# Three edits to the ordering of VectorE and GpSimd work in an audio tower kernel

## The chip, the cores and the metric

The kernel runs on 1 core of one Trainium2 chip. The metric is the device time in microseconds (us) of one execution. Engines are named as in the profile: PE is TensorE (matrix products and transposes), DVE is VectorE, ACT is ScalarE, POOL is GpSimd, SP is the engine that here only issues transfers.

## The reference

The input is x with 8 sequences of 750 rows of 256. What is computed, cut to what matters:

```
h = token(x)                 # pairs of rows: convolution of stride 2 as a product, + mean of the pair,
                             # then a norm over 256 with gamma and beta: 8 x 375 tokens of 256
h = h + attn(layernorm(h))   # W_qkv 256 x 3072, 16 heads of 64, causal softmax, W_out 1024 x 256
h = h + ffn(layernorm(h))    # router 256 x 8, top 1; per expert w1 256 x 2048, a * sigmoid(g), w2 1024 x 256
```

## The kernel before

**Phase one** takes the 8 sequences (called batches, b) in turn, from `emit(-1)` (a prologue that makes the tokens of batch 0) over `emit(0)`, a loop over batches 1 to 6 and `emit(7)` to `emit(8)` (a tail). `rels` says which batches a call works on: 0 is the attention of b itself, 1 is the token part of b + 1, -1 is what comes after the attention of b - 1. Every engine runs the same order written out by hand: 8 pairs of heads (p = 0 to 7), each with three places in which the units of `UNITS` stand (products for q, k, v, the convolution, the output projection, transposes, router). **Phase two**, after it, runs 31 slots of 128 tokens through their experts.

In one pair p the DVE runs, in this order (lines 894 to 953): `mask_max` of both heads (six instructions, scale, mask and maximum of the scores, PSUM to SBUF), `aT_lo`, its takes of place 0, `probs_T` of the first head of the pair before (a copy PSUM to SBUF), `divide` of head 2p (a reciprocal and three TENSOR_SCALAR over probs, SBUF to SBUF), then what this case moves, then takes of place 1, `probs_T` of the second head of the pair before, `divide` of head 2p + 1, takes of place 2, and at the pair's end parts of norms and of the routing (`normalise(rowbuf)` in pair 3, `norm_stats`, `choose` in pair 5, `place_rows` in pair 7). `affine_norm` (lines 823 to 834, pair 3) subtracts the mean and multiplies by gamma (three instructions, z), then multiplies by rstd and adds beta (three, h). `normalise(n1, ...)` (pair 5) is the layernorm ahead of q, k, v of the next batch. `place_rows` (lines 852 to 866) is six small instructions; the last makes `pos`, the rows to which POOL scatters rowbuf with three indirect transfers. The takes of `out2` for the next batch write rowbuf again and wait for those transfers (`rows_sent`).

PE's `scores` of a pair (line 1243 on) wait until both copies of both transposed heads before are out of the banks that they write (`probsT_act`, `probsT_dve`) and until the masks of the pair before are done. PE's `transposes` of the first head wait for the first three masks of the current pair. ACT runs, in a pair: `aT_hi`, `exps` of head 2p (which waits for that head's three masks), takes, `probs_T`, `exps` of head 2p + 1, takes, `split(2p)` in pairs 0 to 5, `probs_T` of the second head, takes, `split(2p + 1)`.

The same phase prepares the experts' weights: 12 chunks of 128x512 per batch. SP loads a chunk, ACT's `split` copies it to raw_hi in a rounded type, POOL's `split` (lines 509 to 521) subtracts raw_hi from raw, in place, in one TENSOR_TENSOR, and SP stores both. Before the change each subtraction also waits for a point in the DVE's order: an even chunk k for the first mask of pair k/2 + 1, an odd one for the end of the first head's division in pair (k - 1)/2 + 1. Between chunks 3 and 4 and between 7 and 8, POOL makes rstd with a small pow.

Of the kernel before, what the change touches and what calls it, by code (L numbers as in the profile page):

```python
# [81 lines left out]
def tower(nc, xT, conv_w, conv_b, gamma, beta, w_qkv, w_out, router_w, router_b,  # L82
          w1, b1, w2, b2, out):
    ctx = ExitStack()
    with ctx:  # L85
# [212 lines left out]
        def nth(batch, per, k):  # L298

            return batch * per + (k + 1)  # L300
# [45 lines left out]
        def stand_alone(engine):  # L346


            engine.sem_inc(waits_passed, 1)
# [132 lines left out]
        @block.gpsimd  # L482
        def _(pool):

            pool.memset(ident[:, :], 0.0).then_inc(pool_const, 1)
            pool.memset(mask[:, :], 0.0).then_inc(pool_const, 1)
            pool.memset(tri[:, :], 1.0).then_inc(pool_const, 1)
            pool.iota(iot[:, 0:NT], pattern=[[TP, NT]], base=0, channel_multiplier=1).then_inc(pool_const, 1)
            pool.iota(iot[:, 8:8 + E], pattern=[[-1, E]], base=E, channel_multiplier=0).then_inc(pool_const, 1)
            pool.iota(iot[:, 16:16 + E], pattern=[[STRIDE, E]], base=0, channel_multiplier=0).then_inc(pool_const, 1)  # L490
            pool.iota(iot[:, 32:63], pattern=[[1, 31]], base=0, channel_multiplier=0).then_inc(pool_const, 1)
            pool.wait_ge(pool_const, 7)
            pool.affine_select(out=ident[:, :], in_=ident[:, :], compare_op=ALU.not_equal, fill=1.0,
                               base=0, pattern=[[-1, 128]], channel_multiplier=1).then_inc(pool_const, 1)

            pool.affine_select(out=mask[:, 2 * TP:], in_=mask[:, 2 * TP:], compare_op=ALU.is_ge, fill=MASKED,
                               base=0, pattern=[[-1, TP]], channel_multiplier=1).then_inc(pool_const, 1)

            pool.affine_select(out=tri[:, :], in_=tri[:, :], compare_op=ALU.is_gt, fill=0.0,
                               base=0, pattern=[[1, 128]], channel_multiplier=-1).then_inc(pool_const, 1)  # L500

            def low_half_q(c):

                cols = slice(0, H * HD)
                pool.wait_ge(w_hi_made, 1 + c)
                pool.tensor_tensor(wq_lo[:, c, cols], wq_raw[:, c, cols], wq_hi[:, c, cols].bitcast(F32),
                                   ALU.subtract).then_inc(w_lo_q_made, 1)

            def split(b, ks, rels):

                for k in ks if 0 in rels else ():
                    pool.wait_ge(chunk_hi_made, b * N_CHUNKS + (k + 1))
                    stand_alone(pool)
                    p = k // 2 + 1
                    if k % 2 == 0:
                        pool.wait_ge(masked, nth(b, NT * H, NT * 2 * p))
                    else:
                        pool.wait_ge(probs_ready, nth(b, H, 2 * p))
                    i = k % N_SPLIT
                    pool.tensor_tensor(raw[:, i, :].bitcast(F32R), raw[:, i, :], raw_hi[:, i, :].bitcast(F32),  # L520
                                       ALU.subtract).then_inc(chunk_lo_made, 1)

            def emit(b, rels):
                first = isinstance(b, int) and b < 0
                if first:
                    low_half_q(0)
                    low_half_q(1)
                split(b, (0, 1, 2, 3), rels)
                if -1 in rels:
                    pool.wait_ge(veps_out, nth(b - 1, 1, 0))  # L530
                    pool.tensor_tensor(rstd[:, 2, :], veps[:, 2, :], halfs[0:TP, :], ALU.pow).then_inc(rstd_out, 1)
                if 1 in rels:
                    pool.wait_ge(veps_made, nth(b + 1, 2, 0))
                    pool.tensor_tensor(rstd[:, 0, :], veps[:, 0, :], halfs[0:TP, :], ALU.pow).then_inc(rstd_made, 1)
                split(b, (4, 5), rels)
                split(b, (6, 7), rels)
                if 1 in rels:
                    pool.wait_ge(veps_made, nth(b + 1, 2, 1))
                    pool.tensor_tensor(rstd[:, 1, :], veps[:, 1, :], halfs[0:TP, :], ALU.pow).then_inc(rstd_made, 1)
                if first:  # L540
                    pool.wait_ge(normed, 2)
                    pool.wait_ge(wo_halved, 1)
                    for c in range(NP):
                        last = pool.tensor_tensor(wo_lo[:, c, :], wo_raw[:, c, :], wo_hi[:, c, :].bitcast(F32),
                                                  ALU.subtract)
                    last.then_inc(wo_halved, 1)
                split(b, (8, 9, 10, 11), rels)
                if -1 in rels:

                    pool.wait_ge(pads_sent, (E + SPARE) * 16)  # L550
                    pool.wait_ge(pos_made, nth(b - 1, 1, 0))
                    stand_alone(pool)
                    for t in range(NT):
                        pool.indirect_dma_start(rows, bass.IndirectOffsetOnAxis(pos[:, t:t + 1], 0),  # L554
                                                rowbuf[:, t, :], None).then_inc(rows_sent, 16)

                if isinstance(b, int) and b == 0:

                    pool.wait_ge(dve_const, 3)
                    for r in [e * STRIDE for e in range(E)] + [E * STRIDE + n * SLOT for n in range(SPARE)]:  # L560
                        pool.dma_start(rows[r:r + SLOT, :], pad[:, :]).then_inc(pads_sent, 16)

            phase_one(pool, emit)


            def slot(s, par):
                pool.wait_ge(y_ready, s + 1)
                stand_alone(pool)
                pool.indirect_dma_start(out, bass.IndirectOffsetOnAxis(ids[:, par:par + 1], 0), yo[:, par, :], None,  # L569
                                        bounds_check=T - 1, oob_is_err=False).then_inc(out_sent[par], 16)  # L570

            with pool.Fori(0, N_SLOTS // 2) as i:
                for par in range(2):
                    slot(2 * i + par, par)
            for s in range(N_SLOTS // 2 * 2, N_SLOTS):
                slot(s, s % 2)
# [147 lines left out]
        def _(ve):  # L724
# [31 lines left out]
            def low_halves(chunks):  # L756

                for n in chunks:
                    i, c = divmod(n, 2)
                    cols = slice(i * H * HD, (i + 1) * H * HD)  # L760
                    ve.wait_ge(w_hi_made, n + 1)
                    V.tensor_tensor(wq_lo[:, c, cols], wq_raw[:, c, cols], wq_hi[:, c, cols].bitcast(F32),
                                    ALU.subtract).then_inc(w_lo_made, 1)
# [53 lines left out]
            def normalise(dst, src, which):  # L817
                for t in range(NT):
                    last = V.tensor_scalar(dst[:, t, 0:D], src(t), mv[:, which, t, 0:1], rstd[:, which, t:t + 1],
                                           ALU.subtract, ALU.mult)  # L820
                return last
# [72 lines left out]
            def emit(b, rels):  # L894
                for p in range(NP):
# [14 lines left out]
                        probs_T(2 * pp, pb)  # L910
                    if 0 in rels:
                        divide(2 * p, b)
                    if p == 3 and 1 in rels:
                        affine_norm(b + 1)
                    if p == 7 and 0 not in rels and 1 in rels:
                        low_halves(range(4, 6))
                    if p == 5 and 1 in rels:
                        ve.wait_ge(rstd_made, nth(b + 1, 2, 1))
                        normalise(n1, lambda t: h1[:, bass.ds(((b + 1) % 2) * (NT * D) + t * D, D)], 1)\
                            .then_inc(normed, 1)  # L920
                        if 0 not in rels:
                            low_halves(range(3, 4))
                    for un in units_of(places[1], rels):
                        take(un, b)
                    if prel in rels:
# [12 lines left out]
                    if p == 2 and 1 in rels:  # L938
                        norm_stats(0, b + 1, stats_made, nth(b + 1, 2 * NT, NT - 1), veps_made)
                        if 0 not in rels:  # L940
                            low_halves(range(2, 3))
                    if p == 5 and -1 in rels:
                        choose(b - 1)
                    if p == 4 and 1 in rels:
# [4 lines left out]
                            V.bn_stats(st6[:, 1, t, :], h1[:, bass.ds(((b + 1) % 2) * (NT * D) + t * D, D)])\  # L949
                                .then_inc(stats_made, 1)  # L950
                        norm_stats(1, b + 1, stats_made, nth(b + 1, 2 * NT, 2 * NT - 1), veps_made)
                    if p == 7 and -1 in rels:
                        place_rows(b - 1)

            ve.wait_ge(pool_const, N_CONST)
            ve.wait_ge(vec_made, 1)
# [473 lines left out]
```

## Time and profile before

| | |
|---|---|
| median of 3 runs | 1006.72 us (1006.2 to 1007.16) |
| profiled execution | 1008.67 us, its span 1006.6 us |
| PE busy | 929.2 us (92%) |
| DVE busy | 715.4 us (71%) |
| ACT busy | 500.8 us (50%) |
| POOL busy | 229.1 us (23%) |

All times of rows are microseconds from the start of the span, so that two rows of different engines can be laid side by side. A row of the timeline merges equal instructions that follow one another (x3); in square brackets stands the idle time of the engine ahead of it and what ended it.

### The profile page before, as it was taken

How to read it: one execution, taken by the hardware profiler on the slowest of the kernel's cores; microseconds unless marked ns; L12 is line 12 of the kernel's file. 1: busy time of each engine (PE TensorE's matmuls, PEld its weight loads, DVE VectorE, ACT ScalarE, POOL GpSimd, SP SyncE). 2: the span in 40 equal slices, each digit the busy share in tenths (PEclk: the TensorE clock that was granted, in tenths of full speed). 3: DMA queues.
4: the chain of work that ended last, by engine and by line, in shares of the span. 5: the costliest groups of instructions: out<-in, count | busy, mean ns of one | idle time of the engine just before them, and what ended most of it. 6: DMA issues, size and time to landing. Idle time of an engine off the chain costs nothing. (4 is left out here: it accounts for less than half of the span.)

```text
span 1006.6 us, 23164 instructions
## 1 busy us (share of the span) xinstructions
PE 929.2 (92%) x6194; PEld 772.9 (77%) x6195; DVE 715.4 (71%) x2386; ACT 500.8 (50%) x1449; POOL 229.1 (23%) x214
## 2 busy tenths in 40 slices
PE   5789999999999999999999999952999999999996
PEld 3667787787877887877887887742888888888885
DVE  3587688678678778868868867645666766766774
ACT  3366666657566566657666676520222222322321
POOL 3423332132223223223223223211011011011011
PEclk9799999999999999999999999985999999999999
DMA  7065555345434445435525526377847577881110
GB/s 263 18 188 188 191 168 180 94 125 177 125 125 146 147 122 160 156 92 159 187 63 168 172 67 187 135 274 305 311 153 294 191 280 294 322 323 54 41 35 6
DMA packets 73785, 168.31 MB, mean 167 GB/s; under 512 B 11435, under 2 KB 33714, under 8 KB 70648
## 3 DMA queue, kind: packets, MB, share of 16 engines
q1 hardware_dynamic: 56448, 146.15, 42.1%
q0 software_dynamic: 8064, 13.26, 4.3%
q10 hardware_dynamic: 9208, 8.21, 2.8%
q8 instruction: 20, 0.33, 0.1%
q14 instruction: 45, 0.37, 0.1%
HBM read 104.00 MB, written 64.55 MB: 167 GB/s over the span
## 5 line engine op out<-in xcount | busy, mean ns | idle before, releaser
L520 POOL TENSOR_TENSOR raw<-raw,raw_hi 128x512 fp32r<-128x512 f32 x96 | 125.0, 1302 | 322.6 <-DVE nmax L876 165.6
L626 ACT ACTIVATE probs<-probs,nmax 125x125 f32<-125x125 f32 (+2 forms) x384 | 188.1, 495 | 9.8 <-DVE nmax L876 9.8
L682 ACT ACTIVATE sg<-gs 128x512 f32<-128x512 f32 x62 | 39.2, 632 | 198.6 <-DVE gs L1093 198.6
L582 ACT ACTIVATE aT_hi<-pv 128x375 fp32r<-128x375 f32 x64 | 31.1, 486 | 173.3 <-PE pv L1288 173.3
L887 DVE TENSOR_SCALAR probs<-probs,rinv 125x125 f32<-125x125 f32 (+2 forms) x384 | 112.3, 350 | 4.5
L1137 PE MATMUL aux<-nT_hi,wq_hi 128*128 128x376 f32 x256 | 97.4, 380 | 1.5 <-DVE nT_lo L775 1.5
L1288 PE MATMUL pv<-probsT,vv 125*64 125x375 f32 (+2 forms) x768 | 95.4, 382 | 1.1 <-DVE probsT L892 0.7
L1137 PE MATMUL aux<-ew,actT_hi 128*128 x496 | 95.8, 291 | 0.4 <-DVE ys L1105 0.4
L569 POOL DMA_INDIRECT out_rows<-yo,ids x31 | 30.2, 974 | 282.5 <-DVE yo L1112 273.7
L1288 PEld LDWEIGHTS pv<-probsT,vv 125*64 125x64 f32 x768 | 49.6, 136 | 52.3 <-issue 41.7
L1137 PE MATMUL sA<-kk,qq 64*125 64x375 f32 (+1 forms) x256 | 70.2, 394 | 20.1 <-DVE probsT L892 11.1
L1137 PE MATMUL aux<-nT_hi,wq_lo 128*128 128x376 f32 x256 | 86.3, 337 | 0.0
L1137 PE MATMUL aux<-nT_lo,wq_hi 128*128 128x376 f32 x256 | 85.7, 335 | 0.0
L1137 PEld LDWEIGHTS sA<-kk,qq 64*125 64x125 f32 x256 | 42.0, 183 | 51.7 <-issue 29.8
L1137 PE MATMUL aux<-ew,xsT_hi 128*128 x248 | 78.2, 396 | 0.0
L1137 PEld LDWEIGHTS aux<-ew,actT_hi 128*128 128x128 f32 x496 | 75.6, 189 | 0.8 <-issue 0.7
L626 ACT ACTIVATION_READ_ACCUMULATOR probs<-probs,nmax 125x1 f32 x384 | 73.4, 191 | 0.0
L876 DVE CUSTOM_DVE_ANT_0 probs<-sA,mask 125x375 f32<-125x375 f32 (+1 forms) x128 | 48.4, 416 | 33.6 <-PE sB L1137 16.0
L1137 PE MATMUL sB<-kk,qq 64*125 64x375 f32 (+1 forms) x256 | 70.9, 397 | 0.0
L1137 PE MATMUL aux<-ew,actT_lo 128*128 x248 | 69.4, 280 | 0.0
L582 ACT ACTIVATE raw_hi<-raw 128x512 fp32r<-128x512 f32 x96 | 60.5, 630 | 3.4 <-DMA raw<-in_w 3.0
L1137 PEld LDWEIGHTS aux<-nT_hi,wq_hi 128*128 128x128 f32 x256 | 48.7, 190 | 11.7 <-issue 9.8
(212 smaller groups left out, 2476.2 us busy)
## 6 DMA issues: line engine op xcount, KB each, us to landing
raw<-in_w SPq DMA_DIRECT2D x96, 256.0 KB, 3.5
expert_w_hi<-raw_hi SPq DMA_DIRECT2D x96, 256.0 KB, 2.0
expert_w_lo<-raw SPq DMA_DIRECT2D x96, 256.0 KB, 2.4
ew<-expert_w_hi SPq DMA_DIRECT2D x8, 3072.0 KB, 10.7
ew<-expert_w_lo SPq DMA_DIRECT2D x8, 3072.0 KB, 10.4
ew<-in_b SPq DMA_DIRECT2D x8, 1024.0 KB, 4.7
xT_in<-in_xT SPq DMA_DIRECT2D x8, 750.0 KB, 4.7
hs<-token_rows ACTq DMA_DIRECT2D x31, 130.0 KB
```

The costliest lines, as they stand in the source:

```text
L520: pool.tensor_tensor(raw[:, i, :].bitcast(F32R), raw[:, i, :], raw_hi[:, i, :].bitcast(F32), ALU.subtract).then_inc(chunk_lo_made, 1)
L569: pool.indirect_dma_start(out, bass.IndirectOffsetOnAxis(ids[:, par:par + 1], 0), yo[:, par, :], None, bounds_check=T - 1, oob_is_err=Fals ...
L582: return nc.scalar.activation(dst, src, ACT.Copy)
L626: last = nc.scalar.activation(s, s, ACT.Exp, bias=nmax[:, h % 4, t:t + 1], scale=-1.0, accum_out=rsum[:, h % 4, t:t + 1])
L682: nc.scalar.activation(sg[:, j, :], gs[:, j, :], ACT.Sigmoid).then_inc(gated, 1)
L876: V.tensor_tensor_reduce(out=probs[:, h % 4, o:o + n], in0=bk[0:TP, bo:bo + n], in1=mask[0:TP, L - n:L], scale=-HD ** -0.5, scalar=3e38, o ...
L887: last = V.tensor_scalar(s, s, rinv[:, h % 4, t:t + 1], None, ALU.mult)
L1137: return nc.tensor.matmul(o, l, r, start=start, stop=stop)
L1288: last = nc.tensor.matmul(pv[a * HD:(a + 1) * HD, first:L], vv[:, p // GP, j, c:c + HD], probsT[:, a, o:o + n], start=(j == 0), stop=(j == ...
```

## The change

Three moves in the DVE's order and two waits taken out of POOL's:

- `affine_norm(b + 1)` (pair 3) and `normalise(n1)` (pair 5) go from behind `divide(2p)` to behind `divide(2p + 1)`, the takes of place 2 and, in pair 3, `normalise(rowbuf)`.
- `place_rows(b - 1)` (pair 7) goes from the pair's end to behind `divide(14)`.
- POOL's subtraction of a chunk waits only for ACT's copy of that chunk. Chunk 8 is subtracted ahead of the second rstd instead of behind it.

```diff
@@ POOL split
                     pool.wait_ge(chunk_hi_made, b * N_CHUNKS + (k + 1))
-                    stand_alone(pool)
-                    p = k // 2 + 1
-                    if k % 2 == 0:
-                        pool.wait_ge(masked, nth(b, NT * H, NT * 2 * p))
-                    else:
-                        pool.wait_ge(probs_ready, nth(b, H, 2 * p))
                     i = k % N_SPLIT
@@ POOL emit
-                split(b, (6, 7), rels)
+                split(b, (6, 7, 8), rels)
...
-                split(b, (8, 9, 10, 11), rels)
+                split(b, (9, 10, 11), rels)
@@ DVE emit
                         divide(2 * p, b)
-                    if p == 3 and 1 in rels:
-                        affine_norm(b + 1)
+                    if p == 7 and -1 in rels:
+                        place_rows(b - 1)
                     if p == 7 and 0 not in rels and 1 in rels:
                         low_halves(range(4, 6))
-                    if p == 5 and 1 in rels:
-                        ve.wait_ge(rstd_made, nth(b + 1, 2, 1))
-                        normalise(n1, lambda t: h1[...], 1).then_inc(normed, 1)
-                        if 0 not in rels:
-                            low_halves(range(3, 4))
...
+                    if p == 3 and 1 in rels:
+                        affine_norm(b + 1)
+                    if p == 5 and 1 in rels:
+                        ve.wait_ge(rstd_made, nth(b + 1, 2, 1))
+                        normalise(n1, lambda t: h1[...], 1).then_inc(normed, 1)
+                        if 0 not in rels:
+                            low_halves(range(3, 4))
                     if p == 5 and -1 in rels:
                         choose(b - 1)
...
-                    if p == 7 and -1 in rels:
-                        place_rows(b - 1)
```

## Rows read from the trace of the kernel before

**Rows 1.** Waits of PE over the whole span: total us, times, longest.
```profile
PE sA L1137 <- DVE probsT L892: 11.1, 9, 1.4
PE sA L1137 <- ACT probsT L582: 8.3, 13, 1.5
```
**Rows 2.** Timeline of PE, batch 3, pairs 3 to 5: start, length.
```profile
308.86 0.49 PE L1275 MATMUL tB<-ident,probs 125*125 125x125 f32 x3
...
312.10 0.55 PE L1137 MATMUL sA<-kk,qq 64*125 64x375 f32 x1 [1.35 <-DVE probsT L892]
...
316.12 0.49 PE L1275 MATMUL sA<-ident,probs 125*125 125x125 f32 x3
...
321.05 0.58 PE L1137 MATMUL sA<-kk,qq 64*125 64x375 f32 x1 [0.40 <-ACT probsT L582]
```
**Rows 3.** Timeline of DVE, batch 3, from pair 3's first division.
```profile
306.94 0.87 DVE L887 TENSOR_SCALAR probs<-probs,rinv 125x125 f32<-125x125 f32 x3
307.72 2.29 DVE L826 SCALAR_TENSOR_TENSOR z<-u,mv,gam 125x256 f32<-125x256 f32 x3
...
311.41 0.54 DVE L892 COPY probsT<-tB 125x375 f32<-125x375 f32 x1
...
312.07 0.87 DVE L887 TENSOR_SCALAR probs<-probs,rinv 125x125 f32<-125x125 f32 x3
312.86 1.05 DVE L819 TENSOR_SCALAR rowbuf<-rowbuf,mv,rstd 125x256 f32<-125x256 f32 x3
313.83 0.55 DVE L876 CUSTOM_DVE_ANT_0 probs<-sA,mask 125x375 f32<-125x375 f32 x1
...
314.50 0.42 DVE L876 CUSTOM_DVE_ANT_0 probs<-tA,mask 125x250 f32<-125x250 f32 x1
```
**Rows 4.** Timeline of ACT, batch 3, pairs 3 and 4.
```profile
309.27 0.64 ACT L582 ACTIVATE raw_hi<-raw 128x512 fp32r<-128x512 f32 x1
...
311.28 0.62 ACT L582 ACTIVATE raw_hi<-raw 128x512 fp32r<-128x512 f32 x1
315.11 0.49 ACT L582 ACTIVATE aT_hi<-pv 128x375 fp32r<-128x375 f32 x1 [3.21 <-PE pv L1288]
315.49 0.40 ACT L626 ACTIVATE probs<-probs,nmax 125x125 f32<-125x125 f32 x1
```
**Rows 5.** Timeline of POOL, batch 3: chunks 5 and 9.
```profile
307.89 1.45 POOL L520 TENSOR_TENSOR raw<-raw,raw_hi 128x512 fp32r<-128x512 f32 x1 [2.04 <-DVE probs L887]
...
327.54 1.37 POOL L520 TENSOR_TENSOR raw<-raw,raw_hi 128x512 fp32r<-128x512 f32 x1 [2.12 <-DVE probs L887]
```
**Rows 6.** Timeline of DVE: n1 in batch 3, a second division in batch 7.
```profile
327.38 2.01 DVE L819 TENSOR_SCALAR n<-h,mv,rstd 125x256 f32 x3
...
603.56 1.45 DVE L887 TENSOR_SCALAR probs<-probs,rinv 125x125 f32<-125x125 f32 x3
```
**Rows 7.** Timeline of POOL: the subtraction beside that division of batch 7.
```profile
603.07 1.27 POOL L520 TENSOR_TENSOR raw<-raw,raw_hi 128x512 fp32r<-128x512 f32 x1 [4.81 <-DVE probs L887]
```
**Rows 8.** All of POOL's subtractions and all z: count, ns min/median/max, first and last start.
```profile
L520 POOL TENSOR_TENSOR raw<-raw,raw_hi x96: 1267/1284/1452, 49.0 to 648.9; 128x512 fp32r<-128x512 f32 x96
...
L826 DVE SCALAR_TENSOR_TENSOR z<-u,mv,gam x24: 471/480/1508, 22.5 to 545.6; 125x256 f32<-125x256 f32 x24
```
**Rows 9.** Timeline of DVE around the end of batch 7 (pair 7, then the tail).
```profile
656.34 0.88 DVE L887 TENSOR_SCALAR probs<-probs,rinv 125x125 f32<-125x125 f32 x3
...
658.95 0.16 DVE L855 COPY cnt<-cnt_new 128x8 f32<-128x8 f32 x1
...
659.52 0.17 DVE L863 CAST pos<-rm 125x3 uint32<-125x3 f32 x1
...
670.64 0.42 DVE L794 TENSOR_TENSOR rowbuf<-aux,h 125x256 f32<-125x256 f32 x1 [5.92 <-DMA token_rows<-rowbuf,pos]
```
**Rows 10.** Timeline of POOL and PE there: first scatter, last product of out2.
```profile
660.65 1.26 POOL L554 DMA_INDIRECT token_rows<-rowbuf,pos  x1 [10.45 <-issue]
...
666.54 0.28 PE L1137 MATMUL aux<-wo_hi,aT_lo 128*125 128x256 f32 x1
```

More of the change, by code:

```diff
@@ L912, in emit @@
                         divide(2 * p, b)
-                    if p == 3 and 1 in rels:
-                        affine_norm(b + 1)
+                    if p == 7 and -1 in rels:
+                        place_rows(b - 1)
                     if p == 7 and 0 not in rels and 1 in rels:
                         low_halves(range(4, 6))
-                    if p == 5 and 1 in rels:
-                        ve.wait_ge(rstd_made, nth(b + 1, 2, 1))
-                        normalise(n1, lambda t: h1[:, bass.ds(((b + 1) % 2) * (NT * D) + t * D, D)], 1)\
-                            .then_inc(normed, 1)
-                        if 0 not in rels:
-                            low_halves(range(3, 4))
                     for un in units_of(places[1], rels):
@@ L941, in emit @@
                             low_halves(range(2, 3))
+                    if p == 3 and 1 in rels:
+                        affine_norm(b + 1)
+                    if p == 5 and 1 in rels:
+                        ve.wait_ge(rstd_made, nth(b + 1, 2, 1))
+                        normalise(n1, lambda t: h1[:, bass.ds(((b + 1) % 2) * (NT * D) + t * D, D)], 1)\
+                            .then_inc(normed, 1)
+                        if 0 not in rels:
+                            low_halves(range(3, 4))
                     if p == 5 and -1 in rels:
```

## The prediction

> **What bounds the kernel now.** I read the page's busy shares, PE's waits, then the timelines of PE, DVE, ACT and POOL over one batch side by side. PE is busy 92% of the span, and in most pairs of a batch of phase one its products follow each other without a gap, so a microsecond in which PE stands still is a microsecond of the time. Its waits name two releasers in phase one: the DVE's copy probsT (11.1 us, 9 times, at most 1.4) and ACT's (8.3 us, 13 times) [rows 1]. In batch 3 both stand at fixed places: 1.35 us ahead of the scores of pair 4, and 0.40 us ahead of those of pair 5 [rows 2]. The first is what the moved affine_norm makes: the second head's scores of pair 3 lie transposed since 308.86 + 0.49 = 309.35 [rows 2], but the DVE is busy with z and h until 311.41 and copies only then [rows 3]. The second is ACT's chain: the scores of pair 4 start at 312.10, the values end and aT_hi runs at 315.11, exps start at 315.49 [rows 4], and from there ACT has no idle time until the probsT copy that lets the scores of pair 5 start at 321.05 [rows 2]. So pair 4 lasts 321.05 - 312.10 = 8.95 us, all of it ACT's.
>
> How late may the masks of a pair start before that chain feels it? The exps need the third mask. Masks start at 313.83, the third ends at 314.50 + 0.42 = 314.92, 1.09 later [rows 3]; exps could start 315.49 - 312.10 = 3.39 after the scores [rows 2, 4]. So masks may start up to 3.39 - 1.09 = 2.30 us after their scores. Now it is 313.83 - 312.10 = 1.73: slack 0.57.
>
> **What a subtraction on POOL costs the DVE.** A subtraction takes 1.28 us at the median; z takes 0.48, but 1.51 at most [rows 8]. The second z runs beside POOL's chunk 5, at 307.89 [rows 5], and the three take 2.29 instead of 1.26 [rows 3]: a DVE instruction that reads two operands of SBUF waits until POOL is through, 1.51 - 0.48 = 1.03. The divisions and n1, SBUF to SBUF with one operand, do so too: in batch 7 a second division starts at 603.56, while POOL runs from 603.07 to 604.34, and its three take 1.45 instead of 0.87 [rows 3, 6, 7]; n1 takes 2.01 with chunk 9, which comes at 327.54, after n1's first instruction had started at 327.38 [rows 5, 6], against 1.05 for the like-sized rowbuf [rows 3]. So POOL gets in between two such instructions. The masks and copies from PSUM keep their lengths. The gates that go are what puts the subtractions beside the masks (even chunks) and behind the first division (odd ones).
>
> **Pair 3 of batches 1 to 6, with batch 3's clock.** Chunks 4 and 5 wait for the rstd between chunks 3 and 4 as before, so chunk 5 now follows chunk 4 and costs the first division at 306.94 at most 0.2. Next the DVE finds the transposes ready at 309.39 (0.04 behind PE's 309.35), copies, inverts, and starts the second division 312.07 - 311.41 = 0.66 later [rows 3], at 310.05. ACT's raw_hi of chunk 6 ends at 309.27 + 0.64 = 309.91 [rows 4]; POOL starts 0.08 later (as at 307.89, behind a division that ends at 307.81 [rows 3, 5]), at 309.99. So this subtraction meets the divisions: +1.2 if it comes first (until 311.27), +1.0 if second. The raw_hi of chunk 7 ends at 311.90 [rows 4] and meets rowbuf or z: +1.0. Without them the DVE needs from the second division to the masks 0.79 for divisions, 0.97 for rowbuf (312.07, 312.86, 313.83 [rows 3]) and, for affine_norm, 311.41 - 307.72 - 1.03 = 2.66 [rows 3, 8]: 310.05 + 4.42 = 314.5. With both meetings 316.7, against 313.83 before.
>
> PE: the scores of pair 4 start 1.28 us earlier, at 310.82 (the gap's start, 312.10 - 1.35, and an issue). But their masks start 316.7 - 310.82 = 5.9 us after them, over the 2.30 allowed; the third ends at 317.8, and PE's transposes, which were at 316.12 [rows 2], wait for it, as do the exps: 317.87 instead of 315.49. ACT has no slack behind them, so the scores of pair 5 move from 321.05 to 323.43: **+2.4 us**. Later pairs cannot win it back, as PE has no gap in them. Six batches: +14.3. The 1.35 us gap at pair 4 closes and a larger one opens half a pair later, at the transposes of pair 4, released by DVE nmax, with one more at pair 5.
>
> From both sides: with no meeting at all, masks at 314.5, exps at 315.65, +0.16 per batch, +1 in six; with one meeting +1.3, +8. Upward, if the second division of pair 4 is met too, its masks are some 0.5 late, and the divisions of pairs 1 and 2 may leak up to 0.5: +3.4, +20. I take +2.4, since the stretch of 4.4 us is all SBUF to SBUF and both raw_hi ends fall inside it or at its edge.
>
> **The other places.** n1 in pair 5: it loses its meeting with chunk 9 (0.96) and gets one with chunk 11 behind the second division, then choose: masks of pair 6 some 1.8 later. PE works through pair 6 without a gap, so nothing; if that cover is short, up to 0.3 per batch, in the range. Batch 0: pair 3 as above but without rowbuf's 0.97, which leaves about +1.5, and 0.5 at pair 5, where ACT sets the pace: +2.0 (0 to 3). Batch 7 has no affine_norm; in pair 3 two meetings (2.2) on divisions and rowbuf push the masks from 1.3 to 3.5 after the scores, 1.2 over the limit; pairs 0 and 1 may pass it by 0.4 each: +2.0 (0 to 3.5). Chunk 8 ahead of rstd: the rstd is needed a pair later, nothing; if its cover fails, one subtraction, 1.3, on n1, which has a pair in hand. SP's stores and loads of chunks follow POOL and come earlier too; no engine's order gets longer by them, nothing.
>
> **place_rows.** In batches 1 to 6 it is 659.69 - 658.95 = 0.74 us [rows 9] that now stands ahead of a copy which PE needs 2 us later, and no more behind the last division: nothing, at most 0.7 a batch either way, as the DVE's work up to the loop's end is the same. At the end it counts: the takes of out2 in the tail wait 5.92 us for the scatter of batch 6's rows, until 670.64 [rows 9], PE having delivered at 666.54 + 0.28 [rows 10]. pos is made at 659.69; now at 656.34 + 0.88 + 0.74 = 657.96, so the scatter (660.65 [rows 10]) and all behind it come 1.7 earlier, well within the 3.8 that PE leaves: **-1.7**.
>
> The Trainium skill (SBUF - State Buffer, section SBUF: two separate sides) says that GpSimd cannot write the descriptors of its own transfers while the DVE holds the shared pair with a two-port operation. The trace of before has only copies from PSUM beside that scatter, so no row shows it; by that rule the scatter would meet the second division (0.87), and the gain would be 0.9.
>
> The same section says that whoever starts first keeps the pair for its whole instruction and the other fully blocks. By that rule each meeting could cost the 1.28 of rows 8 rather than 1.03, in six batches 3 us more; the row of z decides for 1.03 where the DVE had started first.
>
> **Sum.** 14.3 + 2.0 + 2.0 - 1.7 = +16.6 us. The rows are of an execution of 1008.67 us (span 1006.6), so it would take 1025.3; the median of the runs shown is 1006.72, 1.95 below, which gives 1023.3. The mechanism's own range: 1.3 to 3.4 per batch, the rest at its ends, 1013 to 1030.
>
> **Rivals.**
> 1. *The gap just closes* (faster). Pair 4 starts 1.28 earlier and nothing late matters, since masks and exps get slack elsewhere: -1.28 in seven batches and -1.7, 996. For it: the waits name exactly the copy that is set free, and it is the largest one. Against it: ACT's chain of 8.95 us is full. It decides if the masks of pair 4 start within 2.3 us of their scores.
> 2. *The meetings miss*: subtractions fall beside PSUM work after all, masks at 314.5; +0.16 a batch, nothing in 0 and 7, -1.7: 1006. Against: chunk 7's raw_hi ends 1.9 us into the stretch.
> 3. *One meeting of two*: +1.3 in six batches, +1 and +1, -1.7: 1015. This is the low end of the mechanism.
> 4. *It does not do what it says*: POOL stays bound by something else (stores, rstd) and the subtractions barely move: then only the moved blocks count, as in 2, 1006.
>
> **How the numbers follow.** Forecast with both meetings 0.60; rival 3 0.14; rivals 2 and 4 0.12, half of it within 0.2%, a third faster; rival 1 0.14. A measurement of this kernel tells 0.2% (2 us) from no change. Faster: 0.14 + 0.04 = 0.18. Same: 0.06. Slower: 0.60 + 0.14 + 0.02 = 0.76. The range leaves out rival 1 and a little at the top: 1006 to 1030.
>
> **What would show it.** Right: no gap ahead of the scores of pair 4, a gap of some 3 us at its transposes released by DVE nmax, the second division of pair 3 at 1.9 to 2.1 us, rowbuf or z of that pair 1 us long, from the tB transposes of pair 3 (308.86) to the scores of pair 5 (321.05) 14.6 instead of 12.2 us [rows 2], rows_sent 1.7 earlier against the end of batch 7. Wrong: masks of pair 4 within 2.3 us of their scores, divisions of 0.87, that distance at or under 12.2 us.

## The result, and the profile after

The changed kernel takes 1026.56 us (median of 4 runs, 1025.38 to 1027.78), the kernel before in the same comparison 1006.69 (1006.2 to 1007.16): a ratio of 1.0191, interval 1.0178 to 1.0203, so **19.9 us slower**; the forecast was 16.6 slower. The profiled execution took 1025.64 us, its span is 1023.9. The profiled execution of before lay 2 us above its median and most of that was its prologue (the first scores came at 38.82 us, in after at 36.19), so stages are compared from the first scores of batch 0 on:

| stage (start of its scores to the next one's) | before | after | difference |
|---|---|---|---|
| batch 0 | 72.27 | 73.50 | +1.2 |
| batches 1 to 6 | 474.80 | 494.10 | +19.3 |
| batch 7 to the end | 420.70 | 420.10 | -0.6 |
| of it: pairs 0 to 6 of batch 7 | 65.26 | 66.08 | +0.8 |

The sum of the first three, 19.9, is what the medians say. Five of the batches 1 to 6 take 82.0 to 82.2 us and batch 4 takes 83.4; before they took 78.6 to 78.7, but batches 2 and 3 took 80.1 and 80.0. Pair by pair in batch 3, in us:

| pair | 0 | 1 | 2 | 3 | 4 | 5 | 6 | 7 |
|---|---|---|---|---|---|---|---|---|
| before | 12.02 | 9.97 | 9.61 | 10.71 | 8.94 | 9.21 | 10.11 | 9.46 |
| after | 10.60 | 9.97 | 9.61 | 9.29 | 13.19 | 9.77 | 10.11 | 9.49 |

Pair 3 is 1.4 shorter, as its gap ahead of the scores of pair 4 is closed. Pair 4 pays 4.2 for it and pair 5 another 0.56. Pair 0 is 1.4 shorter too, in batches 2 and 3 alone (in batches 4 to 6 by 0.05 to 0.1).

The page of after: busy time, share of the span and instructions of each engine; then, from its list of costly groups, all divisions (busy us, mean ns | idle before them); then PE's waits (total us, times, longest). The same number of divisions took 112.3 us before, at 350 ns.

```profile
PE 938.8 (92%) x6194; PEld 779.9 (76%) x6195; DVE 748.7 (73%) x2386; ACT 501.7 (49%) x1449; POOL 227.9 (22%) x214
...
L881 DVE TENSOR_SCALAR probs<-probs,rinv 125x125 f32<-125x125 f32 (+2 forms) x384 | 148.1, 442 | 4.5
```

```profile
PE sA L1269 <- DVE nmax L870: 18.2, 12, 2.7
...
PE sA L1131 <- ACT probsT L576: 9.0, 13, 1.7
```

The divisions grew by 36 us in all, though nothing was added to them. And of PE's waits, the one for the DVE's copy probsT ahead of the scores (11.1 us, 9 times [rows 1]) has shrunk to 0.8 us, once, while one for `nmax`, the masks' maxima, has come: 18.2 us in 12 places. These are two in each of batches 1 to 6. The timeline of PE in batch 3 of after (start, length, and in brackets the idle time before it with its releaser) shows both, against [rows 2]:

```profile
311.58 0.49 PE L1269 MATMUL tB<-ident,probs 125*125 125x125 f32 x3
...
313.40 0.58 PE L1131 MATMUL sA<-kk,qq 64*125 64x375 f32 x1
...
320.32 0.99 PE L1269 MATMUL sA<-ident,probs 125*125 125x125 f32 x3 [2.74 <-DVE nmax L870]
...
322.37 0.52 PE L1131 MATMUL aux<-nT_hi,wq_lo 128*128 128x376 f32 x1
...
323.29 0.33 PE L1131 MATMUL aux<-nT_hi,wq_lo 128*128 128x376 f32 x1
...
326.60 0.58 PE L1131 MATMUL sA<-kk,qq 64*125 64x375 f32 x1 [0.28 <-ACT probsT L576]
...
331.08 0.59 PE L1269 MATMUL sA<-ident,probs 125*125 125x125 f32 x3 [0.30 <-DVE nmax L870]
```

The scores of pair 4 (313.40) follow without a gap. Half a pair on, PE stands still for 2.74 us ahead of the transposes, and behind that it is slow: the same product of 376 columns takes 0.52 us at 322.37 and 0.33 at 323.29. The three transposes behind the gap take 0.99, those of pair 5, at 331.08, 0.59. Windows of batch 3 of after over the same pair (length, busy time and instructions of PE, its loads, DVE, ACT and POOL, granted clock, DMA share, GB/s):

```profile
313.41:320.00 6.59, 4.17 (x31) 2.64 (x30) 6.38 (x17) 1.60 (x3) 1.97 (x2) 0.99 0.92 311
320.00:323.40 3.40, 3.08 (x12) 3.08 (x13) 3.13 (x14) 3.10 (x13) 0.00 (x0) 0.52 0.06 20
323.40:326.60 3.20, 2.92 (x21) 2.40 (x19) 0.96 (x4) 2.57 (x8) 0.35 (x1) 1.00 0.00 0
```

PE's clock is granted at 0.52 in the 3.4 us from the end of the gap on, that is its level of 1.2 GHz, and is whole again after it. All six batches have such a stretch (from 156.0, 237.9, 319.8, 401.8, 487.1 and 569.0 us; 3.4 us long, in batch 4 6.8). It begins between 0.6 us ahead of the gap's end (batch 4) and 1.35 us behind it (batch 5). In batches 0 to 7 of before there is none.

What made the masks late stands in the DVE's timeline of after, against [rows 3]. From the second division to the masks stands one string of work, SBUF to SBUF: division, rowbuf, z and h. A *meeting* is a subtraction of POOL that runs beside such an instruction of the DVE.

```profile
312.11 0.55 DVE L886 COPY probsT<-tB 125x375 f32<-125x375 f32 x1 [1.58 <-PE tB L1269]
...
312.77 1.87 DVE L881 TENSOR_SCALAR probs<-probs,rinv 125x125 f32<-125x125 f32 x3
314.57 2.01 DVE L813 TENSOR_SCALAR rowbuf<-rowbuf,mv,rstd 125x256 f32<-125x256 f32 x3
316.50 1.26 DVE L820 SCALAR_TENSOR_TENSOR z<-u,mv,gam 125x256 f32<-125x256 f32 x3
317.98 1.28 DVE L826 SCALAR_TENSOR_TENSOR h<-z,rstd,bet 125x256 f32 x3 [0.21 <-DVE z L820]
319.17 0.54 DVE L870 CUSTOM_DVE_ANT_0 probs<-sA,mask 125x375 f32<-125x375 f32 x1
...
326.38 1.80 DVE L881 TENSOR_SCALAR probs<-probs,rinv 125x125 f32<-125x125 f32 x3
...
329.92 0.55 DVE L870 CUSTOM_DVE_ANT_0 probs<-sA,mask 125x375 f32<-125x375 f32 x1
```

and the subtractions beside it, in the timeline of POOL of after:

```profile
312.71 1.27 POOL L514 TENSOR_TENSOR raw<-raw,raw_hi 128x512 fp32r<-128x512 f32 x1 [2.88 <-ACT raw_hi L576]
314.70 1.41 POOL L514 TENSOR_TENSOR raw<-raw,raw_hi 128x512 fp32r<-128x512 f32 x1 [0.72 <-ACT raw_hi L576]
...
326.25 1.27 POOL L514 TENSOR_TENSOR raw<-raw,raw_hi 128x512 fp32r<-128x512 f32 x1 [10.14 <-ACT raw_hi L576]
```

Chunk 6 (312.71 to 313.98) starts 0.06 us ahead of the second division of pair 3, which takes 1.87 us instead of 0.87; all of it falls on the first of its three instructions, which ends at 314.07, just behind the subtraction. Chunk 7 (314.70) lies on rowbuf, 2.01 instead of 1.05; z and h go free. The masks of pair 4 start at 319.17, 5.77 us after their scores, and ACT's exps at 320.30, 6.89 after them, where they came 3.39 after them before [rows 2, 4]. Chunk 8 (326.25) meets the second division of pair 4, which takes 1.80, and so the masks of pair 5 start 3.32 after their scores instead of 2.27, and the gap of 0.30 comes about.

### The profile page after: what moved, and what is told of

Its sections match the earlier page's. It is cut to its first block and busy times, and to the rows that moved or that the text cites. A ratio compares the mean times of both kernels' runs of the same rounds, so it can differ in the third digit from the quotient of the medians.

```text
span 1023.9 us, 22996 instructions
## 1 busy us (share of the span) xinstructions
PE 938.8 (92%) x6194; PEld 779.9 (76%) x6195; DVE 748.7 (73%) x2386; ACT 501.7 (49%) x1449; POOL 227.9 (22%) x214
## 5 line engine op out<-in xcount | busy, mean ns | idle before, releaser
L881 DVE TENSOR_SCALAR probs<-probs,rinv 125x125 f32<-125x125 f32 (+2 forms) x384 | 148.1, 442 | 4.5
L886 DVE COPY probsT<-tB 125x375 f32<-125x375 f32 x64 | 34.9, 546 | 44.9 <-PE tB L1269 44.0
```

Source lines behind the costliest of these rows:

```text
L881: last = V.tensor_scalar(s, s, rinv[:, h % 4, t:t + 1], None, ALU.mult)
L886: V.tensor_copy(probsT[:, h % 2, L:2 * L], narrow[h % 2][0:TP, 0:L]).then_inc(probsT_dve, 1)
```

## Experiments

**The three edits, each alone.** The first question was whether the loss belongs to one of the edits. From the kernel before, e1 takes only the gates out (and sets chunk 8 ahead of the rstd), e2 only moves affine_norm and n1, e3 only moves place_rows.

```
e1, POOL's split, and the chunks:          e2, DVE, end of pair p:
-    stand_alone(pool)                     -  (both behind the first division)
-    pool.wait_ge(masked, ...)             +  if p == 3 and 1 in rels:
-    pool.wait_ge(probs_ready, ...)        +      affine_norm(b + 1)
-split(b, (6, 7), rels)                    +  if p == 5 and 1 in rels:
+split(b, (6, 7, 8), rels)                 +      normalise(n1, ...)

e3, DVE, behind the first division instead of at the end of pair 7:
+    if p == 7 and -1 in rels:
+        place_rows(b - 1)
```

> The kernel before with only the gates of GpSimd's subtractions taken out (and chunk 8 ahead of the second rstd). My theory (meetings in the shared reads of SBUF delay the masks of pair 4): the subtraction of chunk 6 meets h of affine_norm and that of chunk 7 the second division or rowbuf, masks of pair 4 about 2.8 us after their scores instead of 1.73, 0.5 us over what ACT's chain allows, and the second divisions of pairs 0, 1 and 4 take 1.8 us or more; +0.5 to +1.3 us per batch, 1010 to 1015 us. Rival (the order alone, 4.4 us of norms ahead of the masks, makes the loss): masks unmoved or 0.5 late, 1006 to 1008 us.

> The kernel before with only affine_norm and the normalisation into n1 moved behind the second division, all gates kept. My theory: no subtraction falls into the stretch, masks of pair 4 at 3.7 us after their scores, a gap of 0.7 us at PE's transposes of pair 4 in place of the 1.35 us gap ahead of its scores, the scores of pair 5 within 0.3 us of before: 1006 to 1009 us. Rival (the order alone makes the loss): the gap at the transposes is over 2 us and the time above 1018 us.

> The kernel before with only place_rows moved ahead in pair 7. My theory: the scatter of batch 6's rows lands 1.7 us earlier against the last products, the tail shrinks by 1.7 us; in the trace of the changed kernel pair 0 of batches 2 and 3 also took 10.6 instead of 12.0 us, and if place_rows ahead is the cause, that gives 2.8 us more: 1002 to 1005 us. Rival (the shorter pair 0 comes from another part or from the code's place): only 1.7 us, 1005 us, pair 0 of batches 2 and 3 still at 12.0 us.

Measured, against 1007.17 for before: e1 1010.26 (ratio 1.0033, interval 1.0016 to 1.005), e2 1008.3 (1.0008, 0.9998 to 1.0017), e3 1004.16 (0.9968, 0.9955 to 0.9981). Together that is 3.1 + 1.1 - 3.0, about +1 us, where the whole change has +19.9. **No edit carries the loss: some 19 us of it exist only in combination.** The combination is that of gates and norms, by where the time is lost: in pairs 3 to 5, while place_rows stands in pair 7. Gates and norms without place_rows were not run. The lines of DVE in batch 3 of e1:

```profile
308.69 1.55 DVE L826 SCALAR_TENSOR_TENSOR h<-z,rstd,bet 125x256 f32 x1
...
310.81 1.79 DVE L881 TENSOR_SCALAR probs<-probs,rinv 125x125 f32<-125x125 f32 x3
...
313.49 0.53 DVE L870 CUSTOM_DVE_ANT_0 probs<-sA,mask 125x375 f32<-125x375 f32 x1
```

In e1 the meetings are there (h at 1.55, the division at 1.79), but only that division stands ahead of the masks, which start 313.49 - 310.84 = 2.65 after their scores; PE does not wait for them. In e2 the string is there (4.4 us) but no meeting in it; DVE and PE of batch 3 of e2:

```profile
306.76 0.87 DVE L887 TENSOR_SCALAR probs<-probs,rinv 125x125 f32<-125x125 f32 x3
...
311.18 0.54 DVE L876 CUSTOM_DVE_ANT_0 probs<-sA,mask 125x375 f32<-125x375 f32 x1
```

```profile
312.33 0.59 PE L1275 MATMUL sA<-ident,probs 125*125 125x125 f32 x3 [0.77 <-DVE nmax L876]
```

From the division to the masks 311.18 - 306.76 = 4.42 us, just the sum forecast for no meeting; the masks are 3.80 after their scores, and PE waits 0.77. Pair 3 takes 9.29 and pair 4 10.49, against 10.71 and 8.94: what closes at the one place opens at the other, and the two cancel. After a gap of 0.77 the clock stays whole. e3 shows the two things that place_rows does: in the tail the scatter is earlier, and pair 0 of batches 2 and 3 takes 10.60 instead of 12.0, so that all of batches 1 to 6 take 78.61. There the DVE stalls twice in the masks of a batch, just behind the loop's edge. The first stall is ahead of the first mask: 3.12 us in batch 3 of before, 2.37 in e3 and 2.44 in after. The second comes three masks on and is long in batches 2 and 3 alone. It is 3.10 us in batch 3 of before, where PE then waits 0.77 for `nmax` ahead of the second head's transposes; it is 2.46 in e3 and 2.30 in after, where PE does not wait. In batch 4 of before, whose pair 0 takes 10.65, the first stall is 3.12 as well and the second 0.53. The second one, in before and in e3:

```profile
277.09 0.08 DVE L876 DVE_READ_ACCUMULATOR2_ANT nmax<- 125x1 f32 x1 [3.10 <-issue]
```

```profile
273.98 0.08 DVE L876 DVE_READ_ACCUMULATOR2_ANT nmax<- 125x1 f32 x1 [2.46 <-issue]
```

e1 and e2 keep the long pair 0 (12.0); all six other runs, which move place_rows, have the short one. In the profiled executions e3 is 3.2 us shorter in batches 1 to 6 and 2.7 behind them, 5.8 in all. By the medians it is 3.0, as the profiled execution of before lay 1.5 above its median and that of e3 1.3 below; how much of the 3.0 falls to each place is not shown.

**The clock behind the gap.** e4 is after with 14 products of 376 columns, whose results nobody reads, put into the gap ahead of pair 4's first transposes (of all batches, 0 to 7). The masks are as late as in after; only PE does not stand still.

```
+                         if p == 4 and i == 0 and 0 in rels:
+                             un = ("k", 5, 0)
+                             free_bank(un, b)
+                             for n in range(14):
+                                 mm(bank_of(un)[:, 0:LP], wq_hi[:, 0, 0:128], nT_hi[:, 0, :], True, True)
```

> The changed kernel, with 14 products of 376 columns, whose result is overwritten, put on PE ahead of the first transposes of pair 4, where it otherwise stands still for 2.74 us: only work is added. Theory A (the fall of the granted clock to half behind that gap costs 0.6 to 0.8 us per batch, since the products of pair 4 then come late for ACT): the clock stays full, pairs 3 and 4 shrink from 22.5 to about 21.8 us, 1021 to 1024 us. Theory B (ACT's chain from the late masks sets the pair's length whatever PE's clock): 1026 to 1028 us.

Measured: 1016.87 (1016.48 to 1021.05), ratio 1.0114 (1.009 to 1.0137): with work added it is 9.7 us faster than after by the medians (by the ratios, 1.0191 less 1.0114, some 8), more than either theory gave. PE's timeline of batch 3 of e4, whose scores of pairs 4 and 5 stand at 310.83 and 323.30:

```profile
314.86 2.58 PE L1131 MATMUL aux<-nT_hi,wq_hi 128*128 128x376 f32 x14
317.76 0.59 PE L1269 MATMUL sA<-ident,probs 125*125 125x125 f32 x3 [0.33 <-DVE nmax L870]
```

The transposes start 317.76 - 310.83 = 6.93 us after the scores, in after 320.32 - 313.40 = 6.92: the lateness is the same. But no stretch of batches 0 to 6 is at half clock, pair 4 takes 12.46 instead of 13.19, and pair 5 9.21 instead of 9.77, as chunk 8 no longer meets its division (0.87). Batches 1 to 6 take 80.70 each, 9.9 less than in after together. So the half clock costs 0.7 to 0.9 us in pair 4 (2.1 in batch 4, where it lasts longer) and, by moving what comes behind, 0.56 in pair 5. Over six batches that is 6.4 and 3.3, 9.7 of these 9.9. The filler costs something elsewhere: batch 0 takes 0.4 more, and pair 4 of batch 7, where there was next to no gap to fill, takes 11.46 instead of 9.98.

**The meetings.** e5 is after with subtractions of 8 of their 512 columns: the same instructions at the same places, but hardly any time on POOL. It leaves out the other 504 columns of the weights' low parts, so its output is not the kernel's.

```
-  pool.tensor_tensor(raw[:, i, :].bitcast(F32R), raw[:, i, :], raw_hi[:, i, :].bitcast(F32), ...
+  pool.tensor_tensor(raw[:, i, 0:8].bitcast(F32R), raw[:, i, 0:8], raw_hi[:, i, 0:8].bitcast(F32), ...
```

> The changed kernel, each of GpSimd's subtractions cut to 8 of its 512 columns (the rest of the weights' second halves is left out). Everything keeps its place, only the time for which a subtraction holds back a VectorE instruction shrinks. My theory (meetings push the masks of pair 4): second divisions at 0.9 to 1.1 us, masks of pair 4 at 3.7 us after their scores as with the norms moved alone, no fall of the clock, 1002 to 1007 us. Rival (without the gates something else is late, for instance ScalarE or the stores): masks of pair 4 still over 5 us, above 1018 us.

Measured, against 1007.92 for before in this comparison and the ones that follow: 1001.4 (999.92 to 1003.7), ratio 0.9932 (0.9917 to 0.9947), a little under the expected range. All second divisions take 0.87, the masks of pair 4 start 3.80 after their scores as in e2, batches 1 to 6 take 78.73 each, and none has a stretch at half clock. PE waits for `nmax` as in e2:

```profile
PE sA L1269 <- DVE nmax L870: 4.6, 6, 0.8
```

So all that after loses, and some 6 us more, hangs on the subtractions' time beside the DVE. That leaves open which of the twelve in a batch do it.

**Two gates of twelve.** e6 is after with the gates put back for chunks 6 and 7 alone.

```
                     pool.wait_ge(chunk_hi_made, b * N_CHUNKS + (k + 1))
+                    if k in (6, 7):
+                        stand_alone(pool)
+                        p = k // 2 + 1
+                        if k % 2 == 0:
+                            pool.wait_ge(masked, nth(b, NT * H, NT * 2 * p))
+                        else:
+                            pool.wait_ge(probs_ready, nth(b, H, 2 * p))
```

> The changed kernel with the gates kept for chunks 6 and 7 alone, the two that ran beside the norms of pair 3. My theory: these two meetings and what follows them carry nearly all of the interaction; masks of pair 4 at 3.7 to 4.0 us, no half clock, the meetings of pairs 0, 1, 5 stay and cost 0 to 0.5 us per batch: 1005 to 1009 us. Rival (the loss is spread over all pairs): above 1015 us.

Measured: 1004.09 (1003.39 to 1004.67), ratio 0.9964 (0.9951 to 0.9977), 22.5 us under after (whose time is of another comparison, with a before 1.2 us lower) and 1 under the expected range. The DVE in batch 3 of e6, from the second division of pair 3:

```profile
303.82 0.87 DVE L888 TENSOR_SCALAR probs<-probs,rinv 125x125 f32<-125x125 f32 x3
304.61 1.05 DVE L820 TENSOR_SCALAR rowbuf<-rowbuf,mv,rstd 125x256 f32<-125x256 f32 x3
305.58 1.27 DVE L827 SCALAR_TENSOR_TENSOR z<-u,mv,gam 125x256 f32<-125x256 f32 x3
307.06 1.28 DVE L833 SCALAR_TENSOR_TENSOR h<-z,rstd,bet 125x256 f32 x3 [0.21 <-DVE z L827]
308.25 0.54 DVE L877 CUSTOM_DVE_ANT_0 probs<-sA,mask 125x375 f32<-125x375 f32 x1
```

Every length is that of an undisturbed one. The second divisions of pairs 0 and 1 still take 2.94 and 2.17, and the batches take 78.75, as in e2 with every gate kept (78.73 in batch 1): those meetings lie in pairs where PE has enough queued, and cost nothing. The loss of batches 1 to 6 comes from two subtractions per batch, 2 us of DVE time at the one place without slack, and from the half clock and the third meeting that follow from them.

**A better order.** What is left in e6 is the string of 4.4 us ahead of the masks of pair 4. v1 cuts it up, from the kernel before: z stays behind the first division of pair 3, h goes to the end of that pair, rowbuf's normalise behind the first division of pair 4, place_rows ahead; even chunks keep their gate and only odd ones lose it. v2 adds one thing: ACT's copy raw_hi of chunk 2p goes behind the second head's probsT.

```
v1                                                  v2, ACT's pair p
+            def affine_shift(bb):   # h alone      -  if 2 * p < N_CHUNKS:
...                                                 -      split(b, 2 * p, rels)
 if p == 3 and 1 in rels:                               ...   # probs_T of the second head
     affine_norm(b + 1)              # z alone      +  if 2 * p < N_CHUNKS:
+if p == 4 and -1 in rels:                          +      split(b, 2 * p, rels)
+    ve.wait_ge(rstd_out, nth(b - 1, 1, 0))
+    normalise(rowbuf, ...)
+if p == 7 and -1 in rels:
+    place_rows(b - 1)
...
+if p == 3 and 1 in rels:            # pair's end
+    affine_shift(b + 1)
```

> A version from the findings: place_rows ahead; z of affine_norm stays behind the first division of pair 3 (VectorE waits there for TensorE anyway), h goes to the pair's end, normalise(rowbuf) goes to behind the first division of pair 4; even chunks keep their gate at the masks, odd ones lose theirs and so follow the even one, beside PSUM work. My theory: the gap of 1.35 us ahead of the scores of pair 4 closes, masks of pair 4 within 1.5 us of their scores: -1.35 in seven batches and the -3.0 of place_rows alone: 993 to 997 us. Rival (ScalarE's chain takes the gain back in pair 4 or 5): 1000 to 1004 us.

> v1 with ScalarE's copy of an even chunk put behind its copy of the second head's transposed probabilities instead of ahead. My theory: ScalarE's chain that ends in that copy is 0.5 us shorter; it sets the length of pair 4 in every batch (8.95 us, TensorE needs 8.55) and of several pairs in batches 0 and 7: 0.4 in seven batches, 1 to 2 each in batches 0 and 7, 988 to 993 us. Rival (TensorE's own work or the next copy is late by as much): as v1.

Measured: v1 993.16 (991.9 to 993.59), ratio 0.9851 (0.9836 to 0.9866); v2 986.14 (985.39 to 987.41), ratio 0.9786 (0.9772 to 0.9799). Both beat the kernel before and the changed one, and v2 is 2 us under what was expected. The DVE in batch 3 of v1:

```profile
299.92 1.27 DVE L824 SCALAR_TENSOR_TENSOR z<-u,mv,gam 125x256 f32<-125x256 f32 x3
301.58 0.55 DVE L893 COPY probsT<-tB 125x375 f32<-125x375 f32 x1 [0.39 <-PE tB L1278]
...
302.24 0.87 DVE L888 TENSOR_SCALAR probs<-probs,rinv 125x125 f32<-125x125 f32 x3
303.03 1.27 DVE L833 SCALAR_TENSOR_TENSOR h<-z,rstd,bet 125x256 f32 x3
304.22 0.54 DVE L877 CUSTOM_DVE_ANT_0 probs<-sA,mask 125x375 f32<-125x375 f32 x1
```

Here the DVE waits 0.39 for the transposes and no longer the other way round, 304.22 - 302.24 = 1.98 us lie ahead of the masks instead of 6.40, and these start 1.35 after their scores. The pairs 3 and 4 take 9.29 and 8.94: each has the better length of the two kernels, and a batch takes 77.20. Of the 11.6 us that v1 gains in batches 1 to 6, 8.5 are pair 3 and 3.1 pair 0; what the odd gates add is not separated. In v2 pair 4 takes 8.64 and the waits of PE for ACT's probsT have shrunk from 9.0 us in v1 to 1.9; of the waits of v2:

```profile
PE sA L1140 <- DVE probsT L893: 2.3, 3, 0.8
PE sA L1140 <- ACT probsT L580: 1.9, 3, 1.0
```

But only 1.8 of v2's 7.0 us come from batches 1 to 6 (463.18 to 461.38). Batch 0 gives 1.7, and batch 7 to the end 2.3; the rest is the prologue, whose length differs from one execution to the next.

## Why the prediction was near in its total, and where it missed

- **The meetings** (each +1.0): right. Division 1.87 and rowbuf 2.01, as named; they add 1.00 and 0.96. From the division to the masks 4.42 + 2.2 = 6.6 was forecast, with 1.2 for chunk 6 as it comes first. It did come first and still cost 1.00: it is 319.17 - 312.77 = 6.40. The Trainium skill (SBUF - State Buffer, section SBUF: two separate sides) says that whoever starts first keeps the shared pair for its whole instruction; taken at 1.28 a meeting, as the prediction took it, that would have made it 7.0. The trace agrees that the DVE is held until the subtraction ends, but the row of z had the right price.
- **Masks 5.9 after the scores, gap of some 3 at the transposes, released by nmax**: right, 5.77 and 2.74. e5 and e6 show that what lies over the 3.80 of the string without meetings is the two meetings' alone.
- **No gap ahead of the scores of pair 4**: right, pair 3 is 10.71 - 9.29 = 1.42 shorter, and the transposes of pair 3 to the scores of pair 5 are 326.60 - 311.58 = 15.0 us, where 14.6 was forecast and 12.2 measured before.
- **+2.4 per batch**: too low; this is the term that was mis-sized. Pairs 3 to 5 of batch 3 together cost 32.25 - 28.86 = 3.4. The step that failed is the one from "the exps: 317.87 instead of 315.49" to the scores of pair 5 at 323.43: it moved everything behind the gap rigidly, with every duration as before. PE was at half clock there, and pair 4 took 13.19 instead of 323.43 - 310.82 = 12.61, 0.6 more. The second division of pair 4 was then met, which the prediction had only as its upper case (0.5; it cost 0.56). e4 shows both at once: without the half clock pair 4 takes 12.46, and the meeting is gone. Over six batches pairs 3 to 5 cost 22.2 instead of 14.3: 6.1 for the 1.0 more of batch 3, another 1.4 in batch 4, and 0.5 in batches 1, 5 and 6.
- **place_rows in batches 1 to 6, nothing**: wrong. Behind the last division it prolonged the stalls of the DVE at the loop's edge; ahead, pair 0 of batches 2 and 3 is 1.4 shorter (e3). With 0.2 in batches 4 to 6 that gave back 3.1, so that the total of six is 19.3.
- **-1.7 at the end**: right. PE's gap in the tail went from 9.18 to 7.48, the wait of the DVE for the rows from 5.92 [rows 9] to 4.23. The line of DVE in after, and POOL's scatter:

```profile
687.78 0.42 DVE L788 TENSOR_TENSOR rowbuf<-aux,h 125x256 f32<-125x256 f32 x1 [4.23 <-DMA token_rows<-rowbuf,pos]
```

```profile
677.55 1.34 POOL L548 DMA_INDIRECT token_rows<-rowbuf,pos  x1 [16.40 <-issue]
```

  The division beside that scatter ran from 677.22 to 678.09. The rule of the Trainium skill (SBUF - State Buffer, section SBUF: two separate sides) by which the DVE blocks the writing of descriptors would have held it until 678.09, 0.5 us, and left a gain of 1.2 (0.9 as the prediction took it, with the whole division). The scatter took 1.34 instead of 1.26, and the gain was the whole 1.7.
- **Batches 0 and 7, +2.0 each**: too high, +1.2 and +0.8. In batch 7 both meetings came, but the masks of pair 4 started 3.10 after their scores and not 3.5, which cost 0.8 there, and pairs 0 and 1 cost nothing instead of 0.4 each. In batch 0 pairs 3 and 4 cost 1.2 instead of 1.5 and pair 5 nothing instead of 0.5.
- **n1, and the rstd behind chunk 8**: neutral, as said; pair 6 has 10.11 in both. The meeting of chunk 8 itself is the one counted above, in pair 5.

The total hides terms that missed in both directions: forecast 14.3 + 2.0 + 2.0 - 1.7 = 16.6; measured 19.3 (22.2 at pairs 3 to 5 and 0.2 at pair 7 less 3.1 at pair 0) + 1.2 + 0.8 - 1.4 (the 1.7 of the tail less 0.3 elsewhere behind batch 7's pair 6) = 19.9. That 16.6 came so near to 19.9 is in part luck: 7.9 too little at pairs 3 to 5 stands against 3.1 at pair 0 and 2.0 in batches 0 and 7.

Left open: why the half clock of batch 4 lasts twice as long, what the DVE waits for at the loop's edge, and why its second stall is long in batches 2 and 3 alone. The runs show only that place_rows behind the last division lengthens the stalls.

## What to carry to other kernels

Two moves that each cost next to nothing (0.3% and 0.1% here) can cost 2% together, if one fills an engine's stretch ahead of a deadline and the other puts a competitor for SBUF beside that stretch: add up what stands ahead of the next deadline with all of them made, and price meetings only there. Of twelve gates per batch two were worth 22 us, and taking away the other ten changed nothing in the length of a batch (78.75 against 78.73), so take gates away one at a time by the slack of their place. A string of deferrable work is better cut into pieces that each fit a slack than moved as a whole from one gap to the next.

## What the runs showed of the hardware that was not expected

- At the end of a gap of 2.74 us in PE's work, in a stretch otherwise without gaps, the granted clock fell to its lower level, for 3.4 us in five batches (0.52 over that stretch of batch 3) and for 6.8 us in a sixth. Gaps of 0.77 (e2), 1.35 (before) and 1.71 us (batch 0 of after) brought no fall. Filled with products, the same place keeps the whole clock. Work added there made the kernel 9.7 us faster.
- POOL can get in between short DVE instructions more than once: in after the second division of pair 0 of batch 4 takes 2.94 us instead of 0.87, two meetings of 1.03 each. Three short instructions in a row are no protection against a subtraction that is waiting.
